# A graph product with normalised neighbours: the first product's matrix kept on chip instead of being read a second time

## What was changed

The stream still reads A once, but S is now kept. `store` holds the panels 1 to 11 of S, each 16 tiles, in the natural order of rows and columns. Row k's tiles are loaded straight into it (tile (k, b) into panel b, at place k), the transposed columns are added in place, and the lower part, tile (b, k), comes from a PE transpose of the summed tile (`mirror`), which ACT copies out of PSUM into panel k (`store_mirrors`). There are 99 such tiles in 31 groups; the corner of the last four panels is mirrored as before (`mirror_corner`). Column 0 of S, for panel 0, is made in step 0 from transposes of row 0 that are parked in the four accumulator banks of the last panels. So the reload in strips, its stream transposes, adds and identity adds for panels 1 to 11 are gone, and so are the strips of u: u stays in natural order, `u_hi` and `u_lo` (`u_lo` in the place of the loaded x). The later panels take hi from ACT (`rest_high`) and lo from DVE in place (`rest_low`), in the order 3, 2, 1, 11, 10, ..., 4.

Around it: the row sums are no longer made by ACT but come with DVE's add, which becomes a scalar_tensor_tensor with `accum_out` (`add_chunk`), and a small reduce; the column transposes use one PSUM bank and the mirrors the other, where two banks took turns; a chunk never spans the border between panel 11 and panel 12, so rows 1 to 3 have four chunks, rows 4 to 7 three, rows 8 to 11 two and the last four one; POOL's running sum is split at the same border (near, last part, main part); the units of k come in PE's step k + 2, one after each chunk; the strips for the second product are loaded and transposed ahead, during the last later panels, in runs of 128 columns instead of 512, and the stream transpose writes with a stride of four elements instead of in runs of 32; z of the last four panels and of panel 0 is made first.

```diff
+        def row(k, b0, b1):
+            if b1 == 1:
+                return c0[:, 0:1]
+            if b0 >= NR:
+                return lot_sum(k)[:, b0 - NR:b1 - NR]
+            return store[:, b0 - 1:b1 - 1, k]
...
+            if k == 0:
+                return [(0, 1), (1, 5), (5, 9), (9, NR), (NR, NB)]
+            return [(b, min(b + CB, NR)) for b in range(k, NR, CB)] + [(max(k, NR), NB)]
...
+                if k < NR:
+                    sp.dma_start(store[:, k - 1:NR - 1, k], a_rows[k, :, k:NR]).then_inc(s_in[k], 16)
...
-            def u_to_strips(k):
-                part, tile = place_of(k)
-                sp.wait_ge(s_un, k + 1)
-                for a in STRIP_ORDER:
-                    sp.dma_start(u_raw[part:part + S, tile + a],
-                                 un[S * a:S * a + S, k % 2]).then_inc(s_ustrip[k % 2], 16)
...
-            def load_row_strips(m, slot, signal):
-                for s in STRIP_ORDER:
-                    sp.dma_start(row_strips[slot][S * s:S * s + S], a_rows_strips[m, s]).then_inc(signal, 16)
-
-            def load_col_strips(p):
-                for s in STRIP_ORDER:
-                    sp.dma_start(cols[S * s:S * s + S, p % 2], a_cols_strips[p, s]).then_inc(s_col[p % 2], 16)
...
+                    if k > 3:
+                        sp.wait_ge(s_tc, chunk_at(k - 2))
+                    sp.dma_start(col(k, k + 1, NB), a_cols[k, :, k + 1:NB]).then_inc(s_in[k], 16)
+                if k >= SLOTS:
+                    sp.wait_ge(s_prod, k - SLOTS + 1)
+                b = max(k, NR)
+                sp.dma_start(lot_sum(k)[:, b - NR:G], a_rows[k, :, b:NB]).then_inc(s_in[k], 16)
+                sp.dma_start(u_x[:, k], x_rows[k]).then_inc(s_x[k], 16)
...
-            def u_low_strips(n):
-
-                t = U_ORDER[n]
-                pool.wait_ge(s_uhs, n + 1)
-                nc.gpsimd.tensor_tensor(u_lo[:, t], u_raw[:, t], u_hi[:, t], ALU.subtract).then_inc(s_uls, 1)
...
+                        pool.wait_ge(s_ca, last_parts(k))
+                        pool.wait_ge(s_cb, main_parts(k))
+                    pool.wait_ge(s_add, near_chunk(k))
+                    accumulate(k, k + 1, k + 2, s_near)
+                if last_part(k):
+                    pool.wait_ge(s_add, chunk_at(k + 1))
+                    accumulate(k, *last_part(k), s_ca)
...
+                if main_part(k):
+                    accumulate(k, *main_part(k), s_cb)
...
+            def transpose_cols(k, i, b0, b1):
+                pe.wait_ge(s_add, chunk_at(k) + i)
                 for b in range(b0, b1):
-                    src = piece(0 if b == k else 1, k, b, b + 1)[:, 0]
-                    last = nc.tensor.transpose(tp[n % 2][:, b - b0], src, ident[:])
-                last.then_inc(s_t0, 1)
...
+            def mirror(k, n, i, b0, b1):
+                pe.wait_ge(s_add, chunk_at(k) + i + 1)
+                if n:
+                    pe.wait_ge(s_mir, n)
+                for b in range(b0, b1):
+                    last = nc.tensor.transpose(tp[1][:, b - b0], row(k, b, b + 1)[:, 0], ident[:])
+                last.then_inc(s_tm, 1)
...
+            def mirror_corner(k):
+                pe.wait_ge(s_diagl, k - NR + 1)
+                pe.wait_ge(s_mir, MIRRORS)
+                if k > NR:
+                    pe.wait_ge(s_mlo, k - NR)
+                for b in range(k + 1, NB):
+                    last = nc.tensor.transpose(tp[1][:, b - k - 1], row(k, b, b + 1)[:, 0], ident[:])
+                last.then_inc(s_tm, 1)
...
+            def multiply_unit(k, m):
                 if m == 0:
                     pe.wait_ge(s_ul, k + 1)
-                    pe.wait_ge(s_lo0, k + 1)
+                    pe.wait_ge(s_wlo, k + 1)
+                    if k == 0:
+                        pe.wait_ge(s_c0, len(FIRST))
                     if k > NR:
-                        pe.wait_ge(s_add0, chunk_end(k - 1) + 1)
+                        pe.wait_ge(s_mlo, k - NR)
                 if m < G:
-                    last = passes(acc0[m], w0_hi[:, k % LOTS, m], w0_lo[:, k % LOTS, m],
-                                  un_hi[:, k % 3], un_lo[:, k % 3],
+                    last = passes(acc_last[m], lot_hi(k)[:, m], lot_lo(k)[:, m], u_hi[:, k], u_lo[:, k],
                                   k == 0, k == NB - 1)
-                    if m == G - 1:
-                        last.then_inc(s_prod, 1)
                 else:
-                    pe.wait_ge(s_lo, k // CB + 1)
-                    last = passes(acc[0], w_hi[:, 0, k], w_lo[:, 0, k], un_hi[:, k % 3], un_lo[:, k % 3],
+                    pe.wait_ge(s_p0lo, first_group(k) + 1)
+                    last = passes(acc_first, w_hi[:, 0, k], c0_lo[:, k], u_hi[:, k], u_lo[:, k],
                                   k == 0, k == NB - 1)
-                    last.then_inc(s_mm if k == NB - 1 else s_used, 1)
+                    last.then_inc(s_prod, 1)
...
+            def multiply_rest(n, tiles):
+                p = REST[n]
+                for t in tiles:
+                    if t % CB == 0:
+                        pe.wait_ge(s_lo, NC * n + t // CB + 1)
+                    last = passes(acc_rest[n % 2], hi_of(n)[:, t], store_lo[:, p - 1, t], u_hi[:, t], u_lo[:, t],
+                                  t == 0, t == NB - 1)
+                if t == NB - 1:
+                    last.then_inc(s_mm, 1)
...
+            for k in range(1, NB):
+                cols_left = list(enumerate(chunks_of(k)))
+                mirrors_left = [(mirror_at(k - 1) + n, m) for n, m in enumerate(mirrors_of(k - 1))] if 2 <= k <= NR else []
+                units_left = list(range(G + 1)) if k >= 2 else []
...
+                while cols_left or mirrors_left or units_left:
+                    if cols_left:
+                        i, (b0, b1) = cols_left.pop(0)
+                        transpose_cols(k, i, b0, b1)
+                    if mirrors_left:
+                        n, (i, b0, b1) = mirrors_left.pop(0)
+                        mirror(k - 1, n, i, b0, b1)
+                    if units_left:
+                        multiply_unit(k - 2, units_left.pop(0))
+                    if not summed:
...
+            for m in range(G + 1):
+                multiply_unit(NB - 2, m)
+            multiply_rest(0, range(NB - 2))
+            for m in range(G + 1):
+                multiply_unit(NB - 1, m)
+            multiply_rest(0, range(NB - 2, NB))
+            for n in range(1, len(REST)):
+                if n >= 2:
+                    pe.wait_ge(s_zl, G + n)
+                multiply_rest(n, range(NB))
...
+            def store_mirrors(k):
+                for n, (i, b0, b1) in enumerate(mirrors_of(k)):
+                    act.wait_ge(s_tm, mirror_at(k) + n + 1)
+                    nc.scalar.activation(store[:, k - 1, b0:b1], tp[1][:, 0:b1 - b0], ACT.Copy).then_inc(s_mir, 1)
...
+            def add_chunk(k, i, b0, b1):
+                dve.wait_ge(s_tc, chunk_at(k) + i + 1)
+                w = row(k, b0, b1)
+                bank = tp[i % 2 if k == 0 else 0]
+                nc.vector.scalar_tensor_tensor(w, bank[:, 0:b1 - b0], 1.0, w, ALU.mult, ALU.add,
+                                               accum_out=part_sum[:, k, i:i + 1]).then_inc(s_add, 1)
...
+            def first_low(n):
+                dve.wait_ge(s_p0hi, n + 1)
+                b0, b1 = FIRST[n]
+                nc.vector.tensor_tensor(c0_lo[:, b0:b1], c0[:, b0:b1], w_hi[:, 0, b0:b1], ALU.subtract).then_inc(s_p0lo, 1)
...
+            def lot_low(k):
+                dve.wait_ge(s_whi, k + 1)
+
+                dve.wait_ge(s_ca, last_parts(k + 1))
+                dve.wait_ge(s_near, min(k + 1, NB - 1))
+                if 1 <= k < NR:
+                    dve.wait_ge(s_tm, mirror_at(k + 1))
+                elif NR <= k < NB - 1:
+                    dve.wait_ge(s_tm, MIRRORS + k - NR + 1)
+                b = max(k, NR) - NR
+                nc.vector.tensor_tensor(lot_lo(k)[:, b:G], lot_sum(k)[:, b:G], lot_hi(k)[:, b:G],
+                                        ALU.subtract).then_inc(s_wlo, 1)
...
+                if k > NR:
+                    corner_low(k - 1)
+                if k >= 1:
+                    lot_low(k - 1)
+                    u_low(k - 1)
+                    if k - 1 < len(FIRST):
+                        first_low(k - 1)
+                if k == NB - 2:
+                    rest_low(0, range(2))
...
-            def panel1(p, j):
-                begin1(p)
-                sums1(p, j)
-                end1(p, j)
...
+            def turn(q, i, j):
+                g = GROUPS[i]
+                nc.vector.transpose(turned[j][:, CB * g:CB * g + CB].rearrange("p t (q u) -> p u t q", u=NS),
+                                    strips[j][:, :, g].rearrange("p u (t b) -> p u t b", b=S)).then_inc(s_at, 1)
```

More of the change, by code:

```diff
@@ L139, in build @@
[L139 to L150 removed]
+        u_hi = sb("u_hi", [P, NB, D], F32R)
@@ L257, in build, with mirrors_of, mirror_at, first_group @@
-        HALF = NB // 2
```

(67 more changed lines are left out.)

913 lines of the change are left out of this document (344 added, 569 removed).

## The computation

```python
def adjacent_mat(adj):
    adj = adj + jnp.eye(adj.shape[0], dtype=adj.dtype)
    deg = jnp.sum(adj, axis=1)
    dinv = jnp.where(deg > 0, deg ** (-0.5), 0.0).astype(adj.dtype)
    return dinv[:, None] * adj * dinv[None, :]
...
adj = adjacent_mat((A_c + A_c.T) * 0.5)
y = Coefficient2 @ adj      # Coefficient2 is A again
y = y @ x
...
x = _layernorm(x + y, axis=-1)
```

## Where the time went without the edit

| | |
|---|---|
| runs | 442.45 us median of 3 (439.2 to 443.16) |
| the profiled execution | 440.35 us; its span, from the first to the last instruction, is 438.4 us |
| busy share of the span | PE 90%, PEld 72%, DVE 65%, ACT 33%, POOL 26% |
| DMA | 81.98 MB, mean 187 GB/s |
| mean granted TensorE clock | 0.959 of 2.4 GHz |

### Profiler output for the unedited kernel

How to read it: one execution, slowest core, us unless ns; L and a number is a source line. 1 busy time by engine, 2 the same in 40 slices (tenths; PEclk the granted TensorE clock), 3 DMA queues, 4 the chain that set the end, 5 groups by cost and what they waited for, 6 DMA issues and landing times.

```text
span 438.4 us, 5717 instructions
## 1 busy us (share of the span) xinstructions
PE 392.4 (90%) x1724; PEld 316.9 (72%) x1724; DVE 284.1 (65%) x508; ACT 142.5 (33%) x256; POOL 113.1 (26%) x153
## 2 busy tenths in 40 slices
PE   5497899947979859989999999999999999999994
PEld 4375787835847737867777788888888888888883
DVE  1898486536894665567777765766666666666642
ACT  3566467424921321122222231222222222222210
POOL 2669587424892000122222000000000000000000
PEclk9699699979899988999999999999999999999999
DMA  8969999993448999999999587555555555555500
GB/s 279 385 199 290 305 286 268 241 235 79 122 108 189 224 228 230 235 222 224 225 224 223 128 189 212 150 145 147 145 147 144 144 144 144 146 142 147 139 24 24
DMA packets 71967, 81.98 MB, mean 187 GB/s; under 512 B 5776, under 2 KB 44048, under 8 KB 71952
## 3 DMA queue, kind: packets, MB, share of 16 engines
q1 hardware_dynamic: 71952, 81.81, 75.0%
HBM read 65.01 MB, written 4.19 MB: 158 GB/s over the span
## 4 chain that ended last, share of the span: by engine, by line
issue 50%; DMA 18%; DVE 11%; SPq 9%; PE 5%; POOL 3%; ACT 2%; POOLq 0%; DVEq 0%; ACTq 0%
DMA rows<-adj 9%; DMA x_slots<-x 4%; DVE w_lo L791 3%; SPq L298 3%; DMA u_raw<-un 3%; DVE rows L796 2%; DVE cols L759 2%; SPq L314 2%; SPq L309 2%; PE ps L512 2%; DMA cols<-adj 2%; SPq L318 2%; DMA z<-z_raw 1%; POOL rstd L480 1%; POOL cols L447 1%
## 5 line engine op out<-in xcount | busy, mean ns | idle before, releaser
L491 PE MATMUL ps<-z,w_lo 128*128 128x512 f32 x256 | 99.6, 389 | 0.0
L490 PE MATMUL ps<-z,w_hi 128*128 128x512 f32 x256 | 99.6, 389 | 0.0
L489 PE MATMUL ps<-z,w_hi 128*128 128x512 f32 x256 | 99.6, 389 | 0.0
L489 PE MATMUL ps<-u_hi,w_hi 128*128 128x512 f32 x176 | 71.6, 407 | 14.2 <-DVE w_lo L791 11.3
L791 DVE TENSOR_TENSOR w_lo<-cols,w_hi 128x512 fp32r<-128x512 f32 x112 | 80.2, 732 | 5.3 <-ACT w_hi L653 1.4
L744 ACT ACTIVATE w_hi<-cols 128x512 fp32r<-128x512 f32 x64 | 39.8, 633 | 128.0 <-DVE cols L796 128.0
L490 PE MATMUL ps<-u_lo,w_hi 128*128 128x512 f32 x176 | 69.7, 396 | 0.0
L491 PE MATMUL ps<-u_hi,w_lo 128*128 128x512 f32 x176 | 69.5, 395 | 0.0
L480 POOL TENSOR_TENSOR rstd<-var_eps,mhalf 128x1 f32<-128x1 f32 x16 | 8.8, 548 | 187.7 <-DVE var_eps L959 187.7
L491 PEld LDWEIGHTS ps<-z,w_lo 128*128 128x128 f32 x256 | 48.1, 188 | 10.1
L489 PEld LDWEIGHTS ps<-z,w_hi 128*128 128x128 f32 x256 | 48.0, 188 | 10.0
(11 more groups left out here) (71 smaller groups left out, 455.6 us busy)
## 6 DMA issues: line engine op xcount, KB each, us to landing
rows<-adj SPq DMA_DIRECT2D x108, 256.0 KB, 5.0
cols<-adj SPq DMA_DIRECT2D x44, 256.0 KB, 6.4
z<-z_raw SPq DMA_DIRECT2D x64, 128.0 KB, 5.5
x_slots<-x SPq DMA_DIRECT2D x16, 256.0 KB, 7.8
u_raw<-un SPq DMA_DIRECT2D x64, 64.0 KB, 4.5
x_res<-x SPq DMA_DIRECT2D x16, 256.0 KB, 2.6
out<-y_out SPq DMA_DIRECT2D x16, 256.0 KB, 2.1
rows<-adj SPq DMA_DIRECT2D x3, 512.0 KB, 4.9
```

Source lines behind the costliest of these rows:

```text
L489: nc.tensor.matmul(out_, hi, mov_hi, start=first, stop=False)
L490: nc.tensor.matmul(out_, hi, mov_lo, start=False, stop=False)
L491: return nc.tensor.matmul(out_, lo, mov_hi, start=False, stop=last)
```

## Measured

Run time went down by 2.7%.

The changed kernel takes 429.33 us, the median of four runs (428.08 to 430.6), beside 441.4 for the kernel before in the same session: a ratio of 0.9729, 95% interval 0.9667 to 0.9792. It is faster by about 12 us; the forecast was 438. The profiled execution took 428.08 us with a span of 426.3, against 440.35 of the profiled execution before. 41.94 MB were read from HBM, 23.07 fewer than the 65.01 of before.

What follows compares the result with a forecast made beforehand. PE was taken to bound the second product (174.0 + 6.0), reload waits the later panels, and a chain through all engines the stream. X 124.4 plus 313.3 gave 437.7, forecast 438; own range 431 to 444, outer 425 to 452.

Steps and rivals of the forecast that it cites:

- z wait: Before the third later panel, PE waits for the first later panel's z, sixth in order: 3.1 us, up to 9.5.
- rival 1: Stream: ports don't collide and PE's clock stays up in the gaps; X 115 to 120, 428 to 433 us; chance 0.20.
- X: Instant when the stream ends and block 14's units start: forecast 124.4 us, with 313.3 following to the end.
- 21.7 us: Eleven later panels before the change: waits for reloaded strips, u strips and slow clock; some 16 saved, about 14 given back.
- step 0, last add: Stream start: loads land near 6.8, 31 transposes at the cold rate take 7.4, last add at 15.3 us.
- `first_low` against POOL: Stream: panel 0's lo on DVE stands behind POOL's long main sum; half of four collisions, 4.5 us, bounds 0 and 8.9.
- clock after the gaps: End of the stream, steps 13 to 15: slow PE clock after the gaps at three corner mirrors, 2 us.
- A chunk: Stream, one bank: transposes, DVE's add, accumulator and semaphores in series, 0.70 + 0.74 + 0.10 + 0.06 = 1.60 us.
- Rival 2: Stream: all four collide, clock stays at 1.2 GHz in steps 2 to 5; X 135 to 141, 448 to 454 us; chance 0.18.
- Rival 3: Second product: strided transpose writes cost two more clocks per element, exceeding 0.62 us free; +27 us, 465; chance 0.05.
- Rival 4: Stream: 512-byte runs stay under 185 GB/s, so it waits for loads; at 170 about 448 us; chance 0.03.
- Steps 8 to 12: Late stream steps, taken as bound by PE: 25.2 us.

Runs made afterwards that it cites:

- run 6: Changed kernel with the second product's stream transposes writing runs of 32 elements instead of every fourth element (wrong result): 432.32 us.
- Run 2: Changed kernel with the z of the first later panel leaving third instead of sixth: 423.06 us, ratio 0.9603 to the kernel before.
- run 8: Kernel before with only an eighth of each strip reloaded from the third later panel on (wrong result): 425.98 us.
- run 1: Changed kernel with the corner mirror ahead of PE's units in the steps of blocks 13 to 15: 422.49 us, ratio 0.9581 to the kernel before.
- run 4: Changed kernel with each mirror from block 2 on transposing one tile instead of up to four (wrong result): 426.91 us.
- run 5: Changed kernel with both the corner mirror ahead of the units and the first later panel's z third: 415.3 us, ratio 0.9432 to the kernel before.
- run 3: Changed kernel with two one-column DVE instructions ahead of panel 0's lo in the steps of blocks 1 to 4: 439.48 us.
- run 7: Changed kernel with POOL's power and dinv of a block ahead of the column sum of its last part: 424.8 us.

## Afterwards

### Why the prediction was right, and where it was off

The mechanism and the direction held: no reload, no waits for strips, a new z wait before the third later panel, the rest paid in the stream. The outer range, 425 to 452, held the time; the forecast's own, 431 to 444, did not. What came is rival 1 (428 to 433), to which the prediction gave a chance of 0.20. The likeliest value, 438, was 9 us too high: a gain of 4.5 us was forecast and one of 12 measured. So the direction was right by the mechanism, and the size was that of a rival.

**Second product and stride.** Right: 174.0 + 6.0. The transposes took 1.07 us where I expected to see 0.70, and the 0.37 more lie within the 0.62 that are free; run 6 shows that it is the stride and that it is hidden. The Trainium skill's page SBUF — State Buffer, section Door 1: The DMA port swizzle, speaks of a penalty for each new line of 16 bytes; the trace agrees that the strided write costs more, 0.37 us per 512 elements here, under the 0.55 that I had taken as the smaller case. That the lines are the reason no run shows.

**Later panels.** From X to the end I had 313.3, measured 428.08 - 113.70 = 314.4. The z wait was 4.07 instead of 3.1, because a buffer comes round every 6.24 us where I had 13.8 - 8.2 = 5.6 (its own terms, 0.67 + 0.74 + 4 × 0.60 + 2.3, add up to 6.1); the clock behind it cost 114.80 - 108.8 - 4.07 = 1.9 instead of 1.5. The ends outside the span were 1.78 instead of 1.95. Of the 21.7 us the prediction's terms save 17.1, not the 16 that it names; 15.7 were saved. Run 2 shows the cause to be the order of the z's, run 8 the saving to be the reload's.

**The stream.** X was forecast as 124.4 and came at 113.70. By the prediction's own terms, each end of a step taken at the read of the accumulator behind its last add:

| term of the sum | forecast | measured | difference |
|---|---|---|---|
| step 0, last add | 15.3 | 13.48 | -1.8 |
| step 1 | 10.3 | 10.53 | +0.2 |
| steps 2 to 5, with 1.5 of clock | 32.0 | 31.52 | -0.5 |
| `first_low` against POOL | 4.5 | 0 | -4.5 |
| steps 6 and 7 | 13.1 | 12.19 | -0.9 |
| from there to X: gaps 7.1 | 49.2 in all | gaps 5.92 | -1.2 |
| from there to X: clock after the gaps 2 | | 0 | -2.0 |

The sum is -10.7. The step that failed most is `first_low`, where I took half of four collisions: in the profile none happened, because POOL's power took 1.0 us and not 0.80, and DVE came first by 0.08 us. Nor was it chance: in the six profiles that leave these instructions as they are (the one after and runs 1, 2, 4, 5 and 6) all 24 lo's escaped, each with a lead of 0.08 to 0.09 us. Run 3 shows that the price was not too high (two collisions cost 8.0 us and brought 439.48). Half of the term was the price of neither outcome that I had weighed. The second is the clock behind the corner gaps, a term that is there or not, run by run. The third is step 0, where the 31 transposes took 5.8 us and not 7.4, because from 11.4 us on, while they ran, they took half as long:

```profile
9.88 1.06 PE L405 MATMUL ps<-ident,c 128*128 128x128 f32 x4
...
12.23 0.60 PE L405 MATMUL ps<-ident,c 128*128 128x128 f32 x4
```

**A chunk.** Forecast 1.60 in series; in the steps of blocks 3 to 5 the add of four tiles starts 1.44 to 1.57 after the add before it. The add out of PSUM takes 0.69, no more than the plain one, and the accumulator's read 0.08 (41 of them), which in the rows above ends with the add (27.93 + 0.07 and 27.32 + 0.68). The Trainium skill's page VectorE: DVE Perf Modes, section Two Vector instructions with no wait between them, counts a second instruction for the accumulator; the trace agrees that there is one, and here it costs next to nothing.

**Rivals.** Rival 1's condition held (no collision, clock up in the gaps). Rival 2's condition, four collisions, came in no run; run 3, with two extra instructions, has two of them and the low clock from 30 to 50 us, and is at 439.48 already. Rival 3's condition didn't hold (0.37 instead of more than 0.62). Rival 4 neither: the page's slices of the stream show up to 315 GB/s.

**Steps 8 to 12.** I had them bound by PE, at 25.2 us. From u's lo of block 6 to that of block 11 they took 23.93; in run 4, with 20 transposes fewer on PE (some 2.2 us at 0.11), 23.40, and in run 7, with the lot's lo some 0.5 us shorter in each step, 23.70. PE and DVE's chain are that close to each other: shortening one alone returned at most half a us.

### What to carry to other kernels

When work is moved from a reload into a stream, price the waits in the stream one by one and look at what is *queued behind* the last unit: the corner mirrors behind the units and a late place in the z queue were only orders, and two short edits returned some 14 us (429.33 to 415.3). Where the instants of a collision lie 0.1 us apart, rows of the kernel before can't tell which comes first: forecast both outcomes, each with its time and its chance, and not their mean, and move one of the two instructions out of the other's way, as run 7 did with the lot's lo (1.20 to 0.69 us). Before speeding up one engine of a balanced loop, look how far behind the next one lies: in run 4 some 3.6 us taken from PE returned 0.84.

### What the runs showed that I had not expected

A gap of about 2 us on PE does not decide what the clock does. In the six profiles with corner gaps of 2.2, 1.95 and 1.76 us the granted clock fell to half behind 8 of 18 gaps: none of three in the profile after, all three in run 6, whose stream is the same code. A fall cost 1.6 us. Behind the z wait of 4.1 to 4.5 us it fell in all six profiles that had it. The changed kernel's four runs lie in two pairs, 428.08 and 428.21 with a mean clock of 0.974, 430.45 and 430.6 with 0.969 and 0.968. That would fit such falls; where the clock of the second pair fell, no row shows. The kernel of run 5, without these gaps, lies within 1.1 us in six runs.

Between DVE and POOL less than a tenth of a us decided here, and the recorded starts don't tell who wins. With DVE ahead by 0.08 to 0.09 us its lo never waited (24 of 24). With POOL ahead by 0.04 to 0.05, in run 3, the lo waited out the whole sum in two places of four, 3.26 us instead of 0.81 in the first, and not in the other two.
